# One kernel, five orders of work: a slot table for each engine in place of one shared table

## The edit

`SLOTS` becomes five tables, keyed by engine, and `make_plan(engine)` gives each engine an order of its own. The rings' banks follow PE's order, the count on `hi_done` follows ACT's, the counts on `stats_made`, `x_normed` and the like follow DVE's, and the waits for `rstd` follow POOL's. Each engine has the same instructions as before; only their order on each engine differs. On average a step stands 1.2 places from where it stood on PE, 1.6 on DVE, 1.4 on ACT, 0.5 on POOL and 1.0 on SP; the largest moves are three tanh steps (`gate` 0 to 2) on ACT, 19 to 31 places later, and on DVE `f_y` of unit 1 (28 later), `y_stats` and `y_norm` of unit 3 (19 and 12 later) and `y_norm` of unit 4 (22 earlier).

```diff
 SLOTS = {
-    "load_wkcq": (0, 6, 8, 13, 21, 27, 32, 33),
-    "kvT": (12, 26),
...
+    "pe": {
+        "load_ident": (14,),
+        "load_wkcq": (2, 7, 10, 16, 21, 22, 23, 47),
...
+    "pool": {
...
+    "sp": {
...
-def make_plan():
+def make_plan(engine):
 
-    at = [(slot, (name,) + of) for name, all_of in steps().items() for slot, of in zip(SLOTS[name], all_of)]
+    at = [(slot, (name,) + of) for name, all_of in steps().items() for slot, of in zip(SLOTS[engine][name], all_of)]
     return [entry for _, entry in sorted(at)]
...
-    plan = make_plan()
+    plan = {engine: make_plan(engine) for engine in SLOTS}
...
-        for n, entry in enumerate(e for e in plan if e[0] in stages):
+        for n, entry in enumerate(e for e in plan["pe"] if e[0] in stages):
...
-    split_n = nth(SPLIT)
-    stats_n = nth(STATS)
+    split_n = nth(SPLIT, "act")
+    stats_n, rstd_n = nth(STATS, "dve"), nth(STATS, "pool")
...
-            for e in plan:
+            for e in plan["sp"]:
...
-                dve.wait_ge(rstd_made, stats_n[e])
+                dve.wait_ge(rstd_made, rstd_n[e])
```

More of the change, by code:

```diff
@@ L70 @@
[L70 to L84, removed]
@@ L85 @@
-    "q_hi_load": (75, 78, 153, 210, 254, 299, 318, 339),
-    "shiftT": (94, 131, 164, 216, 249, 300, 333, 364),
[6 rows of a table removed]
[L93 to L108, removed]
-    "bc_rows": (335, 336, 337),
-    "f_y": (231, 310, 354, 376, 385, 391, 409, 418),
-    "f_pre": (334, 363, 366, 383, 398, 408, 415, 421),
@@ new lines @@
+    "act": {
+        "load_ident": (4,),
+        "load_wkcq": (3, 10, 16, 19, 30, 32, 34, 36),
+        "load_wqr": (17, 18, 37, 52),
+        "load_wkr": (2,),
+        "load_wq": (20, 28, 59, 83),
+        "load_x": (14, 45),
+        "load_x_rest": (256,),
+        "load_rope": (11,),
+        "load_ctx": (5,),
+        "load_wo": (15, 80),
+        "load_wkckv": (108,),
+        "load_g": (141,),
+        "load_small": (98,),
+        "load_vec": (66,),
+        "load_ffn": (308,),
+        "wkrT": (13, 23),
+        "kv_rope": (6,),
+        "g_tanh": (124,),
+        "kvT": (9, 26),
+        "vecT": (48,),
+        "wkcqT": (0, 8, 22, 24, 25, 38, 41, 74),
+        "qrT": (12, 29, 44, 46),
+        "qk": (27, 35, 55, 57),
+        "foldAT": (31, 42, 60, 61),
+        "foldA": (40, 49, 64, 67),
+        "woT": (58, 65, 68, 71, 87, 88, 89, 109),
+        "foldB": (79, 93, 104, 105),
+        "x_stats": (7, 21, 33, 53, 77, 122, 130, 211),
+        "x_norm": (1, 47, 63, 81, 96, 144, 170, 250),
+        "xT": (39, 82, 137, 218),
+        "gq": (50, 54, 69, 76, 97, 106, 112, 116, 153, 165, 171, 176, 230, 243, 247, 272),
+        "smax": (51, 62, 72, 75, 84, 85, 86, 92, 100, 101, 102, 103, 110, 114, 123, 125, 133, 134, 140, 143, 152,
+            154, 156, 157, 162, 175, 177, 182, 186, 188, 189, 190, 191, 206, 209, 215, 217, 226, 233, 238, 246,
+            249, 251, 252, 260, 263, 271, 279, 290, 295, 299, 301, 302, 303, 304, 305, 306, 312, 320, 333, 338,
+            341, 345, 355),
+        "q_hi_load": (113, 119, 166, 167, 283, 300, 309, 364),
+        "shiftT": (99, 135, 169, 202, 240, 284, 317, 361),
[6 rows of a table added]
+        "ctxT": (128, 150, 185, 193, 225, 229, 255, 266, 292, 298, 334, 339, 366, 376, 402, 410),
+        "out": (149, 195, 258, 262, 343, 350, 392, 405),
+        "out_rest": (224, 275, 293, 352, 353, 377, 396, 408),
+        "y_stats": (118, 145, 237, 278, 307, 380, 387, 413),
+        "y_norm": (194, 220, 265, 335, 351, 386, 390, 411),
+        "yT": (198, 207, 254, 363, 378, 385, 404, 417),
+        "gate": (280, 311, 319, 373, 389, 403, 415, 418),
+        "w_parts": (43, 56, 70, 91, 95, 111, 129, 147, 148, 155, 196, 203, 216, 236, 239, 314),
+        "c_stats": (94, 158, 180, 244, 326),
+        "c_norm": (78, 163, 274, 281, 289),
+        "thoughtT": (132, 164, 248, 277, 313, 321),
+        "agg": (329,),
+        "up": (200, 234, 259, 282),
+        "down": (179, 204, 227, 346),
+        "downT": (120, 210, 342, 367),
+        "bc": (347,),
+        "bc_rows": (323, 327, 328),
+        "f_y": (322, 337, 365, 379, 391, 398, 401, 419),
+        "f_pre": (349, 368, 370, 393, 400, 406, 414, 420),
+        "keep": (416,),
+        "f_norm": (356, 381, 383, 395, 407, 412, 421, 422),
+    },
@@ L528, in _ @@
             pool.wait_ge(q_hi_cleared, 1)
-            for e in plan:
+            for e in plan["pool"]:
                 if e[0] == "kv_rope":
@@ L579, in _ @@
         def _(act):
-            for e in plan:
+            for e in plan["act"]:
                 name = e[0]
@@ L703, in _ @@
             dve.memset(kv_lo[64:65, :, :].bitcast(F32), 1.0).then_inc(ones_row, 1)
-            for e in plan:
+            for e in plan["dve"]:
                 name = e[0]
@@ L907, in _ @@
             pe.wait_ge(ident_in, 16)
-            for e in plan:
+            for e in plan["pe"]:
                 name = e[0]
```

264 lines of the change are left out of this document (240 added, 24 removed), and 36 rows, old and new, of the table SLOTS.

## The program it belongs to

```python
# xattn: H = 16 heads, K = 128, context rows of 64, latent 192, R = 64
q_big = einsum(hidden_q @ Wq.T, w_kc_q)
kv_rope = kv_c * cos + rotate_half(kv_c) * sin
q_r = einsum(q_big, W_qr);  k_r = einsum(kv_rope, W_kr)
attn = softmax(q_r @ k_r.T)
out = (attn @ kv_rope) through w_kc_kv, then @ Wo.T
# ffn: a "thought" from the last row of each sequence, 4 steps, one after the other
thought = layer_norm(x)[:, -1, :] @ agg_w + agg_b
for _ in range(4):
    t = gelu(layer_norm(thought) @ d1_w + d1_b)
    thought = thought + (t @ d2_w + d2_b)
out = layer_norm(x + sigmoid(x @ gate_w + gate_b) * (thought @ bc_w + bc_b))
# x = x + tanh(g_xattn) * xattn(layernorm(x), ctx)
# x = x + tanh(g_ffn)   * ffn(layernorm(x))
```

## Baseline

| | |
|---|---|
| median of 3 runs | 223.18 us (222.08 to 223.69) |
| profiled execution | 222.21 us |
| its span in the profile | 220.4 us |
| mean granted TensorE clock | 0.979 of 2.4 GHz |

### Its profile

The page is one execution under the profiler, slowest core; times in us unless marked ns, Lnnn a source line. Parts: engine busy times, 40 slices in busy tenths (PEclk is TensorE's granted clock), DMA queues, the critical chain, the costliest instruction groups (busy, mean ns, idle before and its releaser), DMA issues.

```text
span 220.4 us, 6285 instructions
## 1 busy us (share of the span) xinstructions
PE 201.5 (91%) x2533; PEld 175.0 (79%) x2533; DVE 171.8 (78%) x407; ACT 105.3 (48%) x191; POOL 77.0 (35%) x161
## 2 busy tenths in 40 slices
PE   7899998999899998988999999899999999999950
PEld 5678986879789996977898978897997999887930
DVE  4265599999986799997895698696764598999774
ACT  2386666357455553335647383547534343525110
POOL 8950020025899476895110200020101113324241
PEclk9999999999999999999999999999999799999995
DMA  6999990986040540000000530001201200010001
GB/s 159 255 270 344 303 268 16 192 217 192 7 97 6 191 97 3 3 0 6 0 3 3 127 68 3 0 3 33 72 0 26 75 21 7 13 38 28 24 24 48
DMA packets 21716, 17.87 MB, mean 81 GB/s; under 512 B 5524, under 2 KB 19892, under 8 KB 21688
## 3 DMA queue, kind: packets, MB, share of 16 engines
q1 hardware_dynamic: 21688, 17.47, 30.4%
HBM read 12.16 MB, written 1.05 MB: 60 GB/s over the span
## 4 chain that ended last, share of the span: by engine, by line
PE 47%; DVE 34%; issue 6%; ACT 6%; POOL 2%; DMA 2%; SPq 2%; POOLq 0%; DVEq 0%; ACTq 0%
PE ps L1064 7%; DVE row_max L765 7%; PE ps L900 4%; PE ps L1032 4%; PE ps L902 4%; PE ps L901 4%; DVE q_split L759 3%; PE ps L1051 3%; PE ps L1053 3%; DVE q_split L757 3%; PE ps L1156 2%; DVE bn L681 2%; DVE ctxn L778 2%; PE ps L1074 2%; DMA wqr<-in_L_xattn_W_qr 2%
## 5 line engine op out<-in xcount | busy, mean ns | idle before, releaser
L644 ACT ACTIVATE probs<-ps 128x512 f32<-128x512 f32 x64 | 36.3, 596 | 35.1 <-PE ps L1053 34.2
L550 POOL TENSOR_SCALAR var_eps<-mean_var 128x1 f32<-128x1 f32 (+1 forms) x29 | 7.2, 247 | 104.5 <-DVE mean_var L682 104.2
L765 DVE TENSOR_REDUCE row_max<-ps 128x2 f32<-128x512 f32 x64 | 42.1, 680 | 1.0 <-PE ps L1032 0.7
L1064 PE MATMUL ps<-kv,probs 128*64 128x65 f32 x1024 | 35.5, 228 | 0.0
L1064 PEld LDWEIGHTS ps<-kv,probs 128*64 128x64 f32 x1024 | 32.9, 142 | 3.2 <-issue 2.7
L1032 PE MATMUL ps<-kv_hi,q_split 128*128 128x256 f32 x128 | 26.0, 300 | 2.3 <-DVE q_split L759 1.4
L1051 PE MATMUL ps<-q_hi,kv_lo 128*128 128x512 f32 x64 | 27.1, 424 | 0.1
L1053 PE MATMUL ps<-q_split,kv_hi 128*128 128x512 f32 x64 | 25.2, 394 | 0.0
L1032 PEld LDWEIGHTS ps<-kv_hi,q_split 128*128 128x128 f32 x128 | 19.8, 189 | 5.8 <-issue 2.2
L900 PE MATMUL ps<-xT_lo,A_hi 128*128 128x256 f32 x64 | 18.6, 291 | 0.1
L900 PE MATMUL ps<-B_lo,ctxT_hi 128*128 128x256 f32 x64 | 18.5, 288 | 0.0
(11 more groups left out here) (149 smaller groups left out, 444.5 us busy)
## 6 DMA issues: line engine op xcount, KB each, us to landing
q_hi<-q_split SPq DMA_DIRECT2D x16, 256.0 KB, 4.2
wq<-in_L_xattn_Wq SPq DMA_DIRECT2D x4, 512.0 KB, 8.1
wo<-in_L_xattn_Wo SPq DMA_DIRECT2D x2, 1024.0 KB, 10.3
w_rest<-in_L_ffn_d_w SPq DMA_DIRECT2D x2, 1024.0 KB, 5.2
wkcq<-in_L_xattn_w_kc_q SPq DMA_DIRECT2D x8, 192.0 KB, 4.3
out_x<-fin SPq DMA_DIRECT2D x8, 128.0 KB
...
```

The lines of the kernel that those rows point to most:

```text
L644: act.activation(probs[:, n % PROBS_BUFS, lb, :], bank(e), ACT.Exp).then_inc(free[place[e]], 1)
L765: dve.reduce_max(row_max[:, s % 2, 2 * j:2 * j + 2], bank(e).rearrange("p (h l) -> p h l", h=2), AX.X).then_inc(free[place[e]], 1)
L1064: ins = pe.matmul(bank(e)[q:q + 64, hh * (DC + 1):(hh + 1) * (DC + 1)], probs[:, n % PROBS_BUFS, lb, hh * P + q:hh * P + q + 64], kv1[:, k ...
```

## A guess before measuring

It saw two nearly full engines, PE and DVE, handing work to each other, with waits left to gain. Its terms sum to -2.95 from the profiled 222.21, plus 0.97 to the median: 220.2 us, 8-in-10 range 216.8 to 224.6.

## On the chip

Faster: a run takes 1.2% less time than it did.

The changed kernel takes 219.47 us (median of 4, 219.36 to 219.90); the kernel before, run beside it, 222.88 us (median of 4, 222.08 to 223.69). The ratio is 0.9875, 95% interval 0.9835 to 0.9915. The profiled execution took 219.46 us with a span of 217.7 us, against 222.21 and 220.4 before. Medians here are of all executions of a kernel; the ratios go by the faster ones alone and are not quotients of these medians. The forecast of 220.2 us was 0.7 us too high. Against the profiled executions its -2.95 stands beside -2.75; the 0.7 comes from the 0.97 that was added to reach the median, since the changed kernel's profiled execution lies at its median. But the parts of the sum came out differently, and the clock's part of one rival came true inside it.

The account below looks back on a forecast made before the run.

Parts of the forecast that it names:

- Term 1: Head: PE idles to about 9.5 us because `kvT` must wait for POOL; +0.4 us, bounds 0 and +0.9.
- Term 2: 22 to 58 us: two `smax` cover DVE's wait at `gq` (0,2), `load_x_rest` goes out later; -0.5 us.
- Term 3: 66 to 79 us: `gq` (2,0) earlier, (2,1) ready when DVE comes, `c_stats` at 78.1 released by a DMA; -0.45 us.
- Term 4: 79 to 121 us: covered PE waits bring `gq` (3,0) earlier, DVE's wait there falling below 0.7; -1.0 us.
- Term 5: 121 to 153 us: PE's gaps before the last three `down` shrink from 3.0 to 1.8, DVE's inside stay; -1.2 us.
- term 6: 153 to 175 us: PE full, same work, half-clock stretch near `bc_rows` may go or recur; 0, bounds -1.7 and +1.7.
- term 7: 175 us to the end: DVE bounds, two waits for `ctxT` filled with `smax`; -0.2 us, bounds -1.0 and +0.8.
- Waits only change place: Rival, chance 0.24: with DVE all but full, PE's covered waits return as waits for ring banks; 222.2 us.
- More than I take: Rival, chance 0.13: gains from 22 to 153 us reach two thirds of bounds, clock holds at `bc_rows`; 217.2 us.
- Slower: the head: Rival, chance 0.13: PE's idle head lets the clock fall, +1.7 us, and later tables wait for late work; 225.5 us.

Follow-up runs that it names:

- experiment 5: Changed kernel with DVE and ACT following PE's changed order for all steps they share with PE; 242.15 us, ratio 1.0912 to the kernel before.
- experiment 1: Changed kernel with all five orders up to the first `gq` put back as before; 218.99 us, ratio 0.985 to the kernel before.
- experiment 2: Changed kernel with the first `kvT` behind the first `qrT` again on PE, ACT and DVE, loads as changed; 219.48 us, ratio 0.9897.
- experiment 7: Kernel before's order on all five engines up to the second `down`, the changed order from there; 220.53 us, ratio 0.9912.
- experiment 6: Changed kernel with PE's order before the second and third `down` put back as before; 220.31 us, ratio 0.9922 to the kernel before.
- experiment 3: Changed kernel with three unused warming matmuls on PE in its pause ahead of the first `kvT`; 218.45 us, ratio 0.9864.
- experiment 4: Changed kernel with `load_x_rest` issued ahead of the first `q_hi` copy on SP; 220.52 us, ratio 0.991 to the kernel before.
- experiment 9: Changed kernel with before's head and `bc_rows` taken apart, two of its three steps moved ahead on PE; 219.42 us, ratio 0.9876.
- experiment 10: Changed kernel with before's head and one full matmul added ahead of the second and third `bc_rows`; 221.31 us, ratio 0.9917.
- experiment 11: Changed kernel with before's head, third `bc_rows` behind a `pv` of unit 5 and DVE's `f_pre` of unit 0 behind that; 217.99 us, ratio 0.9822.
- experiment 12: Changed kernel with three warming matmuls before the first `kvT`, and third `bc_rows` and `f_pre` of unit 0 behind a `pv`; 218.53 us, ratio 0.9811.
- experiment 8: Changed kernel with DVE's `ctxT` back ahead of the third `down` and `pv` back ahead of the fourth; 222.66 us, ratio 1.0009.

## Looking back

### Why the forecast was right, by its own steps

**Term 1, the head (+0.4, measured +2.30): the step that was mis-sized.** Its own mechanism was right: PE idle to 9.47. What the order alone costs is less than the head's own spread. Without a fall the first `gq` stands at 23.18 and 23.41 with the pause filled and 24.04 in experiment 5, against 22.41, 22.48, 22.98, 23.64 and 23.75 in five executions with before's head, so that before's profiled execution was a lucky one. What the term left out is the clock, which I had put into a rival at 0.13. It was at 0.50 in the head in four of five profiled executions with the changed head unfilled, first `gq` at 24.7 to 26.1; the fifth (experiment 5) kept full speed. With the head of before or `kvT` later it was one of seven. "The trace before has PE idle 0.83 us there and keeps full speed" was no argument against: that pause was half as long. But length doesn't settle it either. Elsewhere in before's own trace PE's weight loads pause for 1.80 us and the clock stays full, a row that the forecast passed over:

```profile
39.03 0.53 PEld L1032 LDWEIGHTS ps<-kv_hi,q_split 128*128 128x128 f32 x4 [1.80 <-issue]
```

The Trainium skill says (TensorE: Matmul & The Clock Gate, Part 1) that the clock is halved after an idle window. It pointed at the right place, but these runs don't bear it out as a rule for such pauses: PE was busy for 1.73 of the 3.41 us before the fall in the head, and pauses of 1.80 and 1.83 us had no fall.

**Term 2 (-0.5, measured -0.88).** The 0.41 at `gq` (0,2) went as said, and `load_x_rest` did no harm. That was closer than the term made it: with an earlier head, in experiments 1 and 2, `x_stats` of unit 4 waits 0.25 and 0.29 us for it. Not all of the 0.88 is the order's: experiment 7 keeps before's order here, starts 1.23 us late and makes 0.24 of it good. From there to the second `down`, still in before's order, it makes nothing good, so no such share shows in terms 3 and 4.

**Term 3 (-0.45, measured -0.12).** `gq` (2,0) still waits 1.30, and (2,1) waits 0.52 where I had it ready. `c_stats` runs at 79.85 behind this `gq`, not held by a DMA.

**Term 4 (-1.0, measured -0.80).** The wait at `gq` (3,0) is gone, below the 0.7 that I gave as its sign.

**Term 5 (-1.2, measured -1.63).** PE's gaps are 1.29, and the wait of 1.53 inside `down` stayed, as said. The shares were about right too: the forecast gave 0.5 to PE's `gate` and `smax` before the second `down`, nothing before the third, and 0.6 and 0.64 to DVE's `hid_parts` ahead of `ctxT` and `pv`. Measured are 0.6 and nothing (experiment 6), which leaves 1.0 for the rest; the cut from 1.7 to 1.2 because "DVE has to keep up" wasn't needed. This gain is the firmest of all: the nine traces that keep the changed order there (the changed kernel and experiments 1 to 4 and 9 to 12) have it at 1.61 to 1.64. Undoing DVE's part alone costs 1.8 us of waits (experiment 8), more than the whole term; that before's PE order had other cover is my reading, which no run tests.

**Terms 6 and 7 (0 and -0.2, measured -1.65 together).** The fall behind `bc_rows` didn't recur, in this execution: half of 3.41 us is 1.7, one end of term 6's bounds, and nothing is left for term 7. Where the fall did recur (experiments 1, 2 and 6) the gain from `bc_rows` to the end is 0.11 to 0.15. In the changed kernel's profiled execution there is a fall at 10 us, which cost 1.5, and none at 170, which gained 1.65.

**Sum.** Without the clock: +0.8 (head, 2.30 less 1.5) - 0.88 - 0.12 - 0.80 - 1.63 + 0.07 = -2.6, near the -2.95 of the forecast. The two clock terms nearly cancel, so the forecast was right by its waits and lucky in the clock.

**The rivals.** "Waits only change place" is out as the main story: the waits for `gq` and `down` went and the steps behind them came earlier. It holds between 153 and 175 us, where waits for `pv` have become waits for `ctxT` while PE is full. "More than I take" is near what variants of the changed order do in their best executions: 217.14, 217.44 and 217.91 in experiments 1, 11 and 3, for the 217.2 that it gave. "Slower: the head" was right about the fall and wrong about the sequel. A late head adds no waits of its own: 1.53 us at the first `gq` are 1.54 at the end (the changed kernel against experiment 3), and 1.23 us are 0.99 at the second `down` in experiment 7, with before's order up to there. The lateness of 2.3 us shrank to 0.5 at 120 us because the gains of terms 2 to 4 came all the same.

Still open is what brings the fall at `bc_rows`. Of ten profiled executions in which `bc_rows`, with nothing but experiment 10's matmuls among its passes, starts between 164 and 172 us it struck in five (before and experiments 1, 2, 6 and 10), beginning anywhere from 1.3 us before the end of `bc_rows` to 1.0 us behind it, and not in the other five (the changed kernel and experiments 3, 4, 7 and 8). In the two with the steps moved apart (9, 11) and in experiment 12 it didn't strike, too few to call it a cure. Nor do falls explain all of the spread: one execution of the changed kernel had a mean clock of 0.994 and took 219.36 us, like its three others, which had 0.979 to 0.986; it left no trace to be read.
